# Value products per half in two batches, and the spreading of inverse norms in 32-row products over four PSUM banks

## What was changed

The value products take the 64 rows of one half each, with the 64 columns of `w_scaled` that belong to it, so that there are twice as many, and each half writes a bank of its own. They are evacuated in two batches of eight tiles, not four of four. Each spreading product takes only the 32 rows in which its tile's norm lies; the four tiles of a chunk go to banks 4, 5, 6 and 7, chunk i to columns 128*i and up. The spreading signals once, after all 16 products; the unit vectors of a chunk read four banks. As banks 6 and 7 are now in use, the third pair of similarity products waits for all unit vectors, where the first weighted sum waited before.

```diff
@@ -82,14 +82,14 @@
 
 
 NORMED = (3, 2, 0, 1)
-VALUES_ORDER = (3, 2, 0, 1)
+VALUE_CHUNKS = ((3, 2), (0, 1))
 SQUARED_BY_ACT = (slice(0, BANK), slice(BANK, 2 * BANK), slice(2 * BANK, 2 * BANK + BANK // 2))
 SQUARED_BY_DVE = (slice(3 * BANK, HT), slice(2 * BANK + BANK // 2, 3 * BANK))
 LOW_AHEAD_OF_POOL = 2
-SPREAD_BANKS = (4, 5)
-
-
-VBATCH = 4
+SPREAD_BANK = 4
+
+
+VBATCH = 8
 VALUE_BATCHES = HTILES // VBATCH
 
 ROWS = BANK // IMG
@@ -223,7 +223,11 @@
         PS = ctx.enter_context(nc.psum_tensor("PS", [128, 8, BANK], F32))
 
         def value_sums(v):
-            return PS[:, v, :].rearrange("p (k h d) -> p h k d", h=HALVES, d=C)
+            return PS[:, v * HALVES:(v + 1) * HALVES, :].rearrange("p h (k d) -> p h k d", d=C)
+
+        def values_of_batch(v):
+            first = min(VALUE_CHUNKS[v]) * STEP_TILES
+            return slice(first, first + VBATCH)
 
         consts_loaded, conv_w_loaded, sim_w_loaded, ssm_w_loaded = (
             sem(n) for n in ("consts_loaded", "conv_w_loaded", "sim_w_loaded", "ssm_w_loaded"))
@@ -414,13 +418,11 @@
                 for cols in SQUARED_BY_ACT:
                     nc.scalar.activation(Hsq[:, cols], X[:, cols], ACT.Square, bias=nshift[:],
                                          scale=rstd[:]).then_inc(hsq_ready, 1)
-                for n, v in enumerate(VALUES_ORDER):
-                    if n == 1:
-                        act.wait_ge(n2max_ready, layer + 1)
-                        nc.scalar.activation(nrm[:], n2[:], ACT.Sqrt).then_inc(nrm_ready, 1)
-                    act.wait_ge(t_ready, layer * VALUE_BATCHES + n + 1)
-                    nc.scalar.activation(TW[:, :, v * VBATCH:(v + 1) * VBATCH, :], value_sums(v), ACT.Copy).then_inc(
-                        tw_ready, 1)
+                act.wait_ge(n2max_ready, layer + 1)
+                nc.scalar.activation(nrm[:], n2[:], ACT.Sqrt).then_inc(nrm_ready, 1)
+                for v in range(VALUE_BATCHES):
+                    act.wait_ge(t_ready, layer * VALUE_BATCHES + v + 1)
+                    nc.scalar.activation(TW[:, :, values_of_batch(v), :], value_sums(v), ACT.Copy).then_inc(tw_ready, 1)
 
 
                 def high_part(i):
@@ -615,10 +617,10 @@
                                             ALU.subtract).then_inc(tlo_ready, 1)
 
                 def unit_vectors(i):
-                    dve.wait_ge(bc_ready, layer * CHUNKS + i + 1)
-                    cols = chunk(i)
-                    nc.vector.tensor_tensor(Xn[:, cols], PS[:, SPREAD_BANKS[i % 2], :], Hn[:, cols], ALU.mult).then_inc(
-                        xn_ready, 1)
+                    dve.wait_ge(bc_ready, layer + 1)
+                    spread, Xn_i, Hn_i = (PS[:, SPREAD_BANK:SPREAD_BANK + STEP_TILES, i * 128:(i + 1) * 128],
+                                          *(of[:, chunk(i)].rearrange("p (k n) -> p k n", n=128) for of in (Xn, Hn)))
+                    nc.vector.tensor_tensor(Xn_i, spread, Hn_i, ALU.mult).then_inc(xn_ready, 1)
 
                 def low_part(i):
 
@@ -809,28 +811,32 @@
                     transpose_last_weights()
                 group_means(layer + 2)
 
-                def values(v):
-                    for i in range(VBATCH):
-                        k = v * VBATCH + i
-                        ins = mm(PS[:, v, i * HC:(i + 1) * HC],
-                                 Hn[:, k * 128:(k + 1) * 128], w_scaled[:, layer, :], start=True, stop=True)
-                    ins.then_inc(t_ready, 1)
+                def values(i):
+
+                    v = 0 if i in VALUE_CHUNKS[0] else 1
+                    for k in range(i * STEP_TILES, (i + 1) * STEP_TILES):
+                        at = k - values_of_batch(v).start
+                        for h in range(HALVES):
+                            ins = mm(PS[:, v * HALVES + h, at * C:(at + 1) * C], Hn[half_of(h), k * 128:(k + 1) * 128],
+                                     w_scaled[half_of(h), layer, half_of(h)], start=True, stop=True)
+                    if i == VALUE_CHUNKS[v][-1]:
+                        ins.then_inc(t_ready, 1)
 
                 def spread(i):
-                    if i >= 2:
-                        pe.wait_ge(xn_ready, layer * CHUNKS + i - 1)
+
                     for k in range(STEP_TILES):
-                        ins = mm(PS[:, SPREAD_BANKS[i % 2], k * 128:(k + 1) * 128], row_of[:, i * STEP_TILES + k, :], inv[:],
-                                 start=True, stop=True)
-                    ins.then_inc(bc_ready, 1)
+                        rows = slice(k * 32, (k + 1) * 32)
+                        ins = mm(PS[:, SPREAD_BANK + k, i * 128:(i + 1) * 128], row_of[rows, i * STEP_TILES + k, :],
+                                 inv[rows, :], start=True, stop=True)
+                    return ins
 
                 if layer == 0:
                     pe.wait_ge(rows_of_ready, HTILES // NORM_PACK)
 
                 if layer == 0:
                     pe.wait_ge(wscaled_ready, 1)
-                def wait_normed(v):
-                    pe.wait_ge(h_ready, layer * len(NORMED) + NORMED.index(v) + 1)
+                def wait_normed(i):
+                    pe.wait_ge(h_ready, layer * len(NORMED) + NORMED.index(i) + 1)
 
                 def squared_norms(cols, start=False, stop=False):
                     for k in range(cols.start // 128, cols.stop // 128):
@@ -840,7 +846,7 @@
                                  start=start, stop=stop)
                     return ins
 
-                first_values, *other_values = VALUES_ORDER
+                first_values, *other_values = NORMED
                 if layer == 1:
                     pe.wait_ge(w_last_ready, 1)
                 wait_normed(first_values)
@@ -854,12 +860,13 @@
                 squared_norms(SQUARED_BY_ACT[2], stop=True)
                 pe.wait_ge(hsq_dve_ready, (layer + 1) * len(SQUARED_BY_DVE))
                 squared_norms(SQUARED_BY_DVE[1], stop=True).then_inc(n2_ready, 1)
-                for v in other_values:
-                    wait_normed(v)
-                    values(v)
+                for i in other_values:
+                    wait_normed(i)
+                    values(i)
                 pe.wait_ge(inv_ready, layer + 1)
                 for i in range(CHUNKS):
-                    spread(i)
+                    ins = spread(i)
+                ins.then_inc(bc_ready, 1)
 
                 def similarities(step):
                     group, p = divmod(step, STEPS)
@@ -878,6 +885,8 @@
                     for jj in range(STEP_TILES):
                         pair = step * 2 + jj // 2
                         bank = PAIRS[pair % len(PAIRS)] + jj % 2
+                        if pair == len(PAIRS) - 1 and jj % 2 == 0:
+                            pe.wait_ge(xn_ready, (layer + 1) * CHUNKS)
                         if jj % 2 == 0 and pair >= len(PAIRS):
 
                             pe.wait_ge(relu_done, layer * LSTEPS * 2 + pair - len(PAIRS) + 1)
@@ -911,8 +920,6 @@
 
                     group, p = divmod(step, STEPS)
                     wait_squared(pe, layer, step)
-                    if step == 0:
-                        pe.wait_ge(xn_ready, (layer + 1) * CHUNKS)
                     for jj in range(STEP_TILES):
                         half, tile = divmod(p * STEP_TILES + jj, HTILES)
                         ins = mm(PS[half_of(jj % 2), 4 + group % 2, :], TW[:, half, tile, :],
```

## What the kernel has to compute

```python
x = x + conv3x3(gn(x))          # masked 3x3 convolution
x = x + attention(gn(x), W1)    # layer 0 below
x = x + attention(gn(x), W2)    # layer 1 below
x = x + ssm(gn(x), ...)         # gated short convolution

def attention(x, W):            # 4096 tokens of 64 channels, per image
    t = x @ W                                       # "values"
    xn = x * rsqrt(max(sum(x * x, -1), 1e-12))      # unit vectors
    sim = relu(xn @ xn.T) ** 2
    return sim @ t
```

## Where the time went without the edit

| | |
|---|---|
| time, median of 3 runs | 532.46 us (531.6 to 532.63) |
| the profiled execution | 532.17 us; span of its slowest core 530.2 us |
| busy TensorE, VectorE, ScalarE | 98%, 82%, 84% of the span |
| chain that ended last | TensorE 95%; line 815 (values) 2%, line 823 (spreading) 1% |

### Profiler output for the unedited kernel

How to read it: one execution, slowest core, us unless ns; L and a number is a source line. 1 busy time by engine, 2 the same in 40 slices (tenths; PEclk the granted TensorE clock), 3 DMA queues, 4 the chain that set the end, 5 groups by cost and what they waited for, 6 DMA issues and landing times.

```text
span 529.8 us, 6351 instructions; the slowest of 8 cores (526.8 to 530.2 us)
## 1 busy us (share of the span) xinstructions
PE 518.5 (98%) x2514; PEld 234.1 (44%) x2514; DVE 434.5 (82%) x381; ACT 447.4 (84%) x416; POOL 43.1 (8%) x38
## 2 busy tenths in 40 slices
PE   6999999999999999999999999999999999999996
PEld 6575334444444444444456333444444444444444
DVE  3868958979999899979648948988999799979825
ACT  1238988999999999999947988999999999999944
POOL 3205700000000000000003900000000000000001
PEclk8889999999999999999999999999999999999999
DMA  8301100000000000000000200000000000000000
GB/s 191 93 1 25 46 1 1 0 1 0 0 1 1 2 0 1 0 1 0 1 1 11 56 5 2 0 1 1 1 0 1 0 0 1 0 2 1 1 0 20
DMA packets 5884, 6.22 MB, mean 12 GB/s; under 512 B 2080, under 2 KB 4320, under 8 KB 5856
## 3 DMA queue, kind: packets, MB, share of 16 engines
q1 hardware_dynamic: 5856, 5.84, 4.5%
HBM read 3.74 MB, written 0.26 MB: 8 GB/s over the span
## 4 chain that ended last, share of the span: by engine, by line
PE 95%; DVE 2%; DMA 1%; ACT 1%; issue 0%; SPq 0%
PE PS L904 25%; PE PS L888 22%; PE PS L889 21%; PE PS L918 17%; PE PS L742 2%; PE PS L815 2%; PE PS L823 1%; DMA X<-in_x_dram 1%; PE PS L946 1%; PE PS L779 1%; PE PS L788 1%; DVE X L668 1%; PE PS L781 1%; PE PS L839 1%; DVE bn L489 0%; PE PS L939 0%
## 5 line engine op out<-in xcount | busy, mean ns | idle before, releaser
L440 ACT ACTIVATE R<-PS 128x1024 f32<-128x1024 f32 x256 | 250.5, 1052 | 26.0 <-PE PS L889 26.0
L888 PE MATMUL PS<-XS 128*128 128x512 f16 x512 | 194.4, 380 | 0.3
L449 ACT ACTIVATE P<-R 128x2048 f32<-128x2048 f32 x100 | 194.2, 1944 | 0.0
L889 PE MATMUL PS<-XR,XS 128*128 128x512 f16 x512 | 194.0, 379 | 0.0
L649 DVE TENSOR_TENSOR Pl<-P,Ph 128x2048 f16<-128x2048 f32 x78 | 178.8, 2292 | 2.7
L645 DVE CAST Ph<-P 128x2048 f16<-128x2048 f32 x78 | 95.2, 1221 | 39.0 <-ACT P L449 37.7
L904 PE MATMUL PS<-Ph,TS 128*128 128x512 f16 x312 | 118.2, 379 | 0.0
L904 PE MATMUL PS<-Pl,TS 128*128 128x512 f16 x312 | 118.2, 379 | 0.0
L918 PE MATMUL PS<-P,TW 128*64 128x512 f32 x400 | 95.1, 603 | 0.0
L888 PEld LDWEIGHTS PS<-XS 128*128 128x128 f16 x512 | 49.9, 98 | 91.6 <-ACT R L440 18.4
L889 PEld LDWEIGHTS PS<-XR,XS 128*128 128x128 f16 x512 | 50.1, 98 | 53.9
(11 more groups left out here) (118 smaller groups left out, 197.5 us busy)
## 6 DMA issues: line engine op xcount, KB each, us to landing
strips<-in_strips_dram SPq DMA_DIRECT2D x3, 512.0 KB, 6.6
XR<-XS SPq DMA_DIRECT2D x20, 64.0 KB, 2.0
X<-in_x_dram SPq DMA_DIRECT2D x4, 256.0 KB, 6.9
strips<-in_strips_dram SPq DMA_DIRECT2D x1, 640.0 KB, 9.1
XS<-XR SPq DMA_DIRECT2D x8, 64.0 KB, 1.9
out_dram<-X SPq DMA_DIRECT2D x4, 64.0 KB, 2.0
consts<-in_constants_dram SPq DMA_DIRECT2D x1, 213.0 KB, 7.4
w_diag<-in_L_conv_W_dram SPq DMA_DIRECT2D x4, 16.0 KB, 4.4
```

Source lines behind the costliest of these rows:

```text
L440: nc.scalar.activation(Rr[step % R_SLOTS][:, e * 2 * BANK:(e + 1) * 2 * BANK], PS[:, bank:bank + 2, :].rearrange("p z n -> p (z n)"), ACT. ...
L449: nc.scalar.activation(Pp[step % P_SLOTS], Rr[step % R_SLOTS], ACT.Square).then_inc(sq_done, 1)
L888: mm(PS[:, bank, :], keys, XS[:, queries], start=True, stop=False)
L889: ins = mm(PS[:, bank, :], keys, XR[:, queries], start=False, stop=True)
```

## Measured

The kernel now needs 0.91% more time.

The change made the kernel slower: ratio to the kernel before 1.0091, 95% interval 1.0072 to 1.0109; the profiled execution took 536.98 us where the one before took 532.17 us. Executions in which several cores of a die were granted a much lower clock are left out of the ratios, and where no other execution of a kernel was to be had, the four cores of the other die are compared instead.

The account below looks back on a forecast made before the run. TensorE, 98% busy behind the chain, sets the end, so chain changes count once per layer. About 2 us lost to the clock, 0.4 us gained in layer 0, 0.6 us gained or lost: 533.4 us, range 531.0 to 535.6 us.

Parts of the forecast that it names:

- a shorter batch buys nothing there: Value products, beside VectorE's inverse norms: no gain from a shorter batch, TensorE would wait instead; only layer 0 differs.
- the 3.5 us of the half clock: In the trace of before, half clock (1.2 GHz) after one idle microsecond lasted some 3.5 us; used for the clock loss.
- The gap behind the spreading: Just ahead of the main loop: TensorE idles 2 to 3 us, the clock may halve; loss put at 1 us per layer.
- 0.2 us gained to 0.5 us lost: Spreading, per layer: takes 1.0 to 1.9 us; first unit vector 0.0 to 0.7 us later, second saves 0.20 us.
- The 0.4 us in layer 0: Value products in layer 0, where they hold up the norms: an estimated 0.4 us gained.
- 2 us lost: Start of the main loops: first similarity products at half clock, about 2 us lost in all, 1 us per layer.
- 0.6 us more: Term in the sum: 0.6 us gained beside the 0.4 us of layer 0, or lost on the spreading.
- Its faster case: Clock stays at 2.4 GHz through the gaps, spreading 1.0 us, layer 0 gains 0.4 us: 531.3 us; chance of faster 0.23.

## Afterwards

### Why the prediction fell short

The forecast was 533.4 us, slower by 0.2%, with a range to 535.6 us; it came to 1.0091 times the time before, and the execution that was profiled took 536.98 us. The direction and one part of the mechanism were right, and the larger part was missing. In what follows "chain" is the time from the group norm's last step to the first similarity product of a layer, and "loop" the time from there to the same step of the next group norm.

**The main cause: in layer 0 TensorE's clock stayed at half (1.2 GHz) for 17 us instead of 3.5.** It falls where TensorE idles for about a microsecond, waiting for the group norm; that was so before the change, on six of eight cores, and cost 1.45 to 1.62 us (a chain of 11.27 to 11.44 against 9.82 us). With the new value products it did not come back until the loop. On the slowest core every part then took nearly twice as long: the first value products 1.97 us where a core at full clock took 1.11, the norms 1.93 against 1.08, the other value products 5.39 against 2.90, the spreading 2.09 against 1.17. The sum of these differences is 5.12 us, and the chain took 14.78 us on this core against 9.65 us on the two cores whose clock did not fall there. Against the 11.44 us of the slowest core before that is 3.34 us more, and the loop then ran its first 3 us at half clock as well. The two cores without the fall finished at 528.0 and 529.8 us, the other six at 533.9 to 535.2 us.

**It is the value products, not the spreading.** With the small value products alone the chain took 14.6 to 15.8 us on seven of eight cores, and the half clock lasted 10 to 14 us; with the small spreading alone the chain took at most 11.4 us, as before. With both it lasted 17 us. That fits the short spreading with idle time behind it, in place of the 128-row spreading during which the clock came back, but was not tried by itself. With eight instead of three products of ones (products whose results nothing reads) ahead of the values, so that the clock did not fall there, the whole change had a chain of 9.65 us on all eight cores. The long chain is what this removes; the total, on another chip, was still 1.0089 times the time before, since its loops lost more (below). The Trainium skill's page "TensorE: Matmul & The Clock Gate" (Part 1) says that the clock is throttled by default and that activity releases it; in this trace TensorE's rows were busy without a break from 34 to 44 us and the clock stayed at 0.50, so the kind of products mattered as well as their being there. Which property of them did (rows, columns, number, or the banks that they write) was not tried.

**The step that failed.** The prediction treated the value products as neutral ("a shorter batch buys nothing there") and looked for the clock only behind the spreading. It took the 3.5 us of the half clock from the trace of before as a fixed length, and put nothing for the value products at half clock. Measured, the half clock lasted 17 us; the value products behind the norms took 5.39 us in place of 2.90, ran on for 2.6 us after VectorE had the inverse norms ready, and so no longer ran beside VectorE's work. The 3.5 us belonged to what TensorE ran then. The profile had the risk in view: the clock was at 0.54 exactly when the value products began, and those were what the change replaced.

**The gap behind the spreading: right, and rightly sized at first.** The spreading shrank to 1.17 us, TensorE idled 2.72 us, and the loop began at half clock. The prediction put this at 1 us per layer; layer 1 went from 241.3 to 242.4 us, which is 1.07 us: 1.25 lost in the loop, 0.17 gained in the chain. On that other chip, with the earlier fall taken away, the same gap cost 2.5 us in the loops where the half clock lasted 6.5 us, and nothing in a loop ahead of which the clock did not fall (231.47 us). With ten products of ones in the gap as well, the loops without a stretch at the granted clock of 0.81 (told below) took 231.41 us again. Chain and loop of layer 0 then come to 241.06 us, against 241.23 us in the kernel before with eight products of ones: with the clock kept up, the change is worth 0.17 us per layer.

**The gains.** The spreading gained 0.17 us per layer, where 0.2 us gained to 0.5 us lost was forecast: VectorE starts as late as before and only the wait ahead of the second unit vector goes. The 0.4 us in layer 0 did not come, because the small value products are not shorter: the 48 records took 2.90 us and the 24 records before took 2.94 us at full clock. The two halves of a pair do run side by side, their records starting 7 to 36 ns apart; but each pair starts 112 ns after the pair before it, and that was also the distance of the records of 128 rows and 128 columns. Halving the columns bought nothing, and there are as many pairs as there were products.

**The sum.** On the slowest cores of the two profiles layer 0 took 247.31 us against 242.86 (3.34 us more in the chain, 1.11 us more in the loop), layer 1 242.26 against 241.31, and the group norm of layer 0 came 0.45 us earlier, which no run here ties to the change: 4.45 + 0.95 - 0.45 = 4.95 us, of the measured 535.2 - 530.2 = 5.0 us of span. The forecast's own sum does not quite close. From 532.46 us, 2 us lost and 0.4 us gained make 534.1 us; 533.4 us counts 0.6 us more as gained, where the working gives the spreading at most 0.2 us per layer. Its faster case, at full clock with the same gains, comes to 531.7 us and not to 531.3 us.

### What to carry to other kernels

Where a change makes TensorE's products smaller, look in the trace at the granted clock of the stretch in which they run: if it is at half there, the time that it needs to come back may change with the products, and a few microseconds of busy work can stay at 1.2 GHz throughout. Where a change shortens work on an engine that then waits for a chain on others, price the idle time too: 2.8 us saved in the spreading became 2.7 us of waiting and 1.3 us of slower loop. Compare cores with each other before running anything: two cores that escaped the fall had already shown what it cost, 14.78 against 9.65 us of chain. That the value products kept the clock down took the two halves of the change run alone.

### What the runs showed of the hardware

- Products on fewer rows ran side by side, but at one pace. At full clock the records of 128 rows and 128 columns started 112 ns apart. The value products of 64 rows and 64 columns started in pairs, the spreading products of 32 rows and 128 columns in fours (7 ns from one to the next), and pairs as well as fours mostly came 112 ns apart too. So the spreading went from 3.99 to 1.17 us, 3.4 times faster, and the value products, which gave up half their columns for the second row group, gained nothing (48 records in 2.90 us, 24 in 2.94 us before). At half clock the pairs and fours came some 213 ns apart. What sets this pace was not tried.
- The granted clock has shown a third value, 0.81, in stretches of 4 to 15 us, the first of them 8 to 19 us into a loop, on two of the chips, with the change and, on four cores, without it. Two neighbouring cores (0 and 1, 2 and 3, and so on) showed most of these at the same lengths: with the small spreading alone 5.87 and then 5.08 us on cores 0 and 1, 7.88 and then 8.48 us on cores 2 and 3. A stretch of 15 us cost a loop 2.6 us. Its cause was not looked for.
- A short run of products of ones was enough: with five more in the kernel before, the chain of layer 0 took 9.81 to 9.85 us on all eight cores instead of up to 11.44 us, and the slowest of cores 0 to 3 finished 0.75 us sooner.
